# One block for both attention layers and the stage between them, with layer 1's first three iterations behind that stage

### What does this kernel compute?

```python
def _attn(q_in, ctx, Wq, bq, Wk, bk, Wv, bv, Wo, bo, ...):   # 16 heads of 16
    q, k, v = q_in @ Wq + bq, ctx @ Wk + bk, ctx @ Wv + bv  # layer 0: each W has + 2 * A @ B
    # layer 1: rotary position embedding on q and k
    attn = softmax(q @ k.T / sqrt(16))
    return (attn @ v) @ Wo + bo

def _ffn0(x):                       # the stage between
    real = x @ cos(theta + theta_noise)
    imag = x @ sin(phi + phi_noise)
    return sqrt(real * real + imag * imag)

x = x + _attn0(layernorm(x), ctx)
x = x + _ffn0(layernorm(x))
x = x + _attn1(layernorm(x), ctx)
x = x + _ffn1(layernorm(x))         # weights and activations rounded to 8 and 16 bits, gelu between two matmuls
```

### What was edited?

The blocks `start`, attention layer 0, `cos_sin_ffn` and attention layer 1 become one block, with one set of tiles (`Shared`), so that no engine waits for the others at the borders but by semaphores. `start` is taken apart: 8 tiles of x are loaded and their statistics taken first, the weights and the preparation of layer 0 come next, and the other 56 tiles are loaded after iteration -3 of layer 0 is issued and their statistics taken by VectorE after iterations -3 and -2. The stage between loads its matrices during layer 0's last iteration and works on them in it, keeps its tiles in those of the attention (`tr` is now one bank, `eo`, and not two), has its 32 iterations written out in place of a loop, and starts before layer 0's last three iterations (32, 33, 34), which stand before its steps -1, 1 and 3 (`DRAIN`). Layer 1's weights are loaded in this stage and prepared on GpSimd, TensorE and VectorE do their part of it after step 10, and the root and inverse for its normalisation are taken in four groups of eight sequences. On TensorE, ScalarE and VectorE layer 1's first three iterations (28, 29, 30) stand behind the stage's last step, 33 (`HEAD`); SyncE and GpSimd go through them in their own order. Layer 0's weights are split into high and low parts by VectorE (q, k) and GpSimd (v, o) together.

```diff
+class Shared:
...
+        self.prob = [sb(f"prob{j}", [P, NT, HJ, KT, S]) for j in range(2)]
...
+        self.s_bank = ps("s_bank", [P, 2, KT, S])
+        self.t_bank = ps("t_bank", [P, 2, KT, S])
+        self.eo = ps("eo", [P, KT, S])
+        self.misc = [ps(f"misc{j}", [P, KT, S]) for j in range(3)]
...
+    ctx_in = [kqr[:, j, :, :] for j in range(2)]
+    raw = {n: prob[layer][:, layer, j, :, :] for j, n in enumerate("qkvo")}
...
+    LOADED = (0, 8, 22, 36, 50, TILES)
...
+            xt = src["x"].rearrange("b (t p) f -> p (b t) f", p=P)
+            sp.dma_start(x_res[:, 0:LOADED[1], :], xt[:, 0:LOADED[1], :]).then_inc(sem["x_load0"], 16)
+            sp.dma_start(ident[:, :], src["ident"]).then_inc(sem["ident"], 16)
...
+    def sync_rest_of_x(sp):
+        xt = src["x"].rearrange("b (t p) f -> p (b t) f", p=P)
+        for j in range(1, 5):
+            sp.dma_start(x_res[:, LOADED[j]:LOADED[j + 1], :], xt[:, LOADED[j]:LOADED[j + 1], :]).then_inc(sem[f"x_load{j}"], 16)
...
+                        if rope and n <= lo + 1:
+                            sp.wait_ge(f_sem["pe_mm"], B)
+                            sp.wait_ge(f_sem["dve_x"], B)
...
+    def vector_statistics(dve, j):
+        dve.wait_ge(sem[f"x_load{j}"], 16)
+        count = LOADED[j + 1] - LOADED[j]
+        after(dve, sem["x_stats"], j)
+        for t in range(count):
...
-def start(core, x, x_res, stats, consts, src):
...
-def cos_sin_ffn(core, x_res, stats, consts, src):
...
+def cos_sin_ffn(sem, l_sem, tiles, x_res, stats, consts, src):
...
+    ang = tiles.kq[:, :, :, :]
+    noise = tiles.kqr[:, :, :, :]
+    cs = tiles.kqr[:, :, :, :].rearrange("p k j d -> p k (j d)")
+    xT = [flat(tiles.qst[1])[:, width * j:width * (j + 1)].rearrange("p (c k s) -> p c k s", c=2, k=KT) for j in range(2)]
...
+    tr = tiles.eo
+    ri = [bank[:, :, :, :].rearrange("p n t s -> p n (t s)") for bank in (tiles.s_bank, tiles.t_bank)]
...
+    def sync_begin(sp):
+        sp.wait_ge(l_sem["pool_low"], B)
+        sp.wait_ge(l_sem["pool_c"], B)
+        for j, (a, b) in enumerate((("theta", "theta_noise"), ("phi", "phi_noise"))):
+            sp.dma_start(ang[:, :, j, :], src[a].rearrange("(k p) o -> p k o", p=P)).then_inc(sem["load"], 16)
+            sp.dma_start(noise[:, :, j, :], src[b].rearrange("(k p) o -> p k o", p=P)).then_inc(sem["load"], 16)
...
+    def tensor_program(pe):
+        def step(i):
+            n, q = i + 1, (i + 1) % 2
+            if n < B:
+                pe.wait_ge(sem["act_xn"], n + 1)
+                if n == 0:
+                    pe.wait_ge(l_sem["act_eo"], 2 * B)
+                after(pe, sem["dve_xT"], n)
+                for k in range(KT):
                     for t in range(NT):
+                        ins = pe.transpose(tr[:, k, P * t:P * (t + 1)], xn[q][:, t, P * k:P * (k + 1)], ident[:, :])
+                ins.then_inc(sem["pe_xT"], 1)
+            n, q = i, i % 2
+            if 0 <= n < B:
+                if n == 0:
+                    pe.wait_ge(sem["cs"], 5)
+                    pe.wait_ge(l_sem["dve_s"], 16 * B)
+                    pe.wait_ge(l_sem["act_p"], 16 * B)
+                pe.wait_ge(sem["dve_xT"], n + 1)
+                after(pe, sem["act_sq"], n - 1)
...
+    def scalar_program(act):
+        def normalise(n):
+            act.wait_ge(sem["rstd"], 4 if 2 * n < early else 8)
+            if n == 0:
+                act.wait_ge(l_sem["pe_pv"], 4 * B - 2)
+            after(act, sem["pe_xT"], n - 1)
...
-        start(core, a["x"], x_res, stats, consts, a)
-        for layer in range(2):
-            scratch = {"r": nc.dram_tensor(f"r_scratch{layer}", [H * S], F32).ap(), "c": c_scratch}
-            w = {n[3:]: ap for n, ap in a.items() if n.startswith(f"L{layer}_")}
-            attention(core, layer, sem, w, x_res, stats, extent, consts, a, scratch)
-            if layer == 0:
-                cos_sin_ffn(core, x_res, stats, consts, a)
...
+            angles_at = min(me1[1] + 1, 15) if me1[0] == 0 else 1
+            DRAIN = {B: -1, B + 1: 1}
+            HEAD = {i: B + 1 for i in range(l1.first, last)}
+            BEGIN, EIGHT = 10, 8
+            def drains(j):
+                return [i for i in range(B, l0.end) if DRAIN.get(i, 3) == j]
+            def heads(j):
+                return [i for i, at in HEAD.items() if at == j]
+            def roots(j):
+                return [g for g in range(B // EIGHT) if EIGHT * (g + 1) + 1 == j]
+            block = shared.enter_context(nc.Block())
+            @block.sync
+            def _(sp):
+                l0_step, l1_step = l0.program[0](sp), l1.program[0](sp)
+                l0.begin[0](sp)
+                for i in range(l0.first, l0.end):
+                    if i == last:
+                        f0.begin[0](sp)
+                    l0_step(i)
+                    if i == l0.first + 1:
+                        sync_rest_of_x(sp)
+                l1.begin[0](sp)
+                for i in range(l1.first, l1.end):
+                    l1_step(i)
...
+            @block.tensor
+            def _(pe):
+                l0_step, l1_step, f0_step = l0.program[2](pe), l1.program[2](pe), f0.program[2](pe)
+                l0.begin[2](pe)
+                for i in range(l0.first, B):
+                    l0_step(i)
+                for j in range(f0.first, f0.end):
+                    for i in drains(j):
+                        l0_step(i)
+                    f0_step(j)
+                    if j == BEGIN:
+                        l1.begin[2](pe)
+                    for i in heads(j):
+                        l1_step(i)
+                for i in range(last, l1.end):
+                    l1_step(i)
+            @block.scalar
+            def _(act):
+                l0_step, l1_step, f0_step = l0.program[3](act), l1.program[3](act), f0.program[3](act)
+                l0.begin[3](act)
+                for i in range(l0.first, B):
+                    if i == 0:
+                        act.wait_ge(sem["x_stats"], 5)
+                        l0_root(act, rest)
+                    l0_step(i)
+                f0.begin[3](act)
+                f0_root(act, 0)
+                for j in range(f0.first, f0.end):
+                    for i in drains(j):
+                        l0_step(i)
+                    if j == 5:
+                        f0_root(act, 1)
+                    f0_step(j)
+                    if j == BEGIN:
+                        l1.begin[3](act)
+                    for g in roots(j):
+                        act.wait_ge(f_sem["dve_st"], EIGHT * (g + 1))
+                        l1_root(act, slice(2 * EIGHT * g, 2 * EIGHT * (g + 1)))
+                    for i in heads(j):
+                        l1_step(i)
+                for i in range(last, l1.end):
+                    l1_step(i)
+            @block.vector
+            def _(dve):
+                l0_step, l1_step, f0_step = l0.program[4](dve), l1.program[4](dve), f0.program[4](dve)
+                for j, (n, value) in enumerate((("eps", EPS), ("minus_magic", -MAGIC), ("magic", MAGIC))):
+                    dve.memset(consts[n][:, :], value).then_inc(sem["const_set"], 1)
+                dve.wait_ge(sem["const_set"], 3)
+                l0.begin[4](dve)
+                for i in range(l0.first, last):
+                    if i == 0:
+                        l0_inverse(dve, 1, rest)
+                    l0_step(i)
+                    if i == l0.first + 1:
+                        for j in (1, 2):
+                            l0_statistics(dve, j)
+                    if i == l0.first + 2:
+                        for j in (3, 4):
+                            l0_statistics(dve, j)
+                l0_step(last, angles_at, f0.begin[4])
+                f0_variance(dve, 0)
+                angle_parts(dve)
+                f0_inverse(dve, 0)
+                for j in range(f0.first, f0.end):
+                    for i in drains(j):
+                        l0_step(i)
+                    if j == 5:
+                        f0_variance(dve, 1)
+                        f0_inverse(dve, 1)
+                    f0_step(j)
+                    if j == BEGIN:
+                        l1.begin[4](dve)
+                    for g in roots(j):
+                        l1_inverse(dve, g, slice(2 * EIGHT * g, 2 * EIGHT * (g + 1)))
+                    for i in heads(j):
+                        l1_step(i)
+                for i in range(last, l1.end):
+                    l1_step(i)
```

More of the change, by code:

```diff
@@ L1 @@
 from contextlib import ExitStack
+from dataclasses import dataclass
 import numpy as np
@@ L31 @@
 TWO_PI = 2 * np.pi
+ROWS = 3 * HD
+HJ = HT // 2
+VS = HD + 1
+MR = 2 * HJ * KT * NT
 def after(eng, sem, value):
@@ L109, in attention @@
+def attention(core, layer, sem, f_sem, tiles, w, x_res, stats, extent, consts, src, scratch):
     nc = core.nc
     rope = layer == 1
[L111 to L148, removed]
@@ new lines, in attention @@
+    t_bank = [tiles.t_bank[:, j, :, :] for j in range(2)]
```

(73 more changed lines are left out.)

1155 lines of the change are left out of this document (584 added, 571 removed).

### What did one profiled run look like?

One profiled execution on the slowest core, in us unless ns is written; L12 is line 12 of the kernel. 1 busy time (PEld: TensorE's weight loads), 2 busy tenths in 40 slices (PEclk: granted clock), 3 DMA queues, 4 the chain that ended last, 5 costly groups with the idle time before them and its releaser, 6 DMA issues. The chain is left out here.

```text
span 1989.7 us, 39510 instructions
## 1 busy us (share of the span) xinstructions
PE 1665.4 (84%) x13992; PEld 1259.2 (63%) x13992; DVE 1316.0 (66%) x2605; ACT 1219.0 (61%) x2189; POOL 831.3 (42%) x664
## 2 busy tenths in 40 slices
PE   0799999999999948957889999999989848884987
PEld 0567767766666526845666666666666526663987
DVE  5367776767777626853666676676776635776986
ACT  0166666666666518933666666666666527885975
POOL 0334554545545210025466566566566212221432
PEclk9889999999999858975989999999999768997999
DMA  6456676666666410025766776666776413556775
GB/s 193 89 127 153 154 155 147 150 146 153 145 151 154 95 39 0 0 73 109 148 143 140 149 147 142 145 151 142 151 150 132 94 42 127 219 221 278 254 250 194
DMA packets 152462, 281.25 MB, mean 141 GB/s; under 512 B 39888, under 2 KB 66128, under 8 KB 144080
## 3 DMA queue, kind: packets, MB, share of 16 engines
q1 hardware_dynamic: 152288, 278.96, 56.2%
HBM read 89.99 MB, written 59.77 MB: 75 GB/s over the span
## 5 line engine op out<-in xcount | busy, mean ns | idle before, releaser
L585 DVE TENSOR_REDUCE L_negm<-L_s_bank 128x2 f32<-128x512 f32 x1024 | 666.0, 684 | 431.3 <-PE L_s_bank L403 423.2
L506 ACT ACTIVATE L_prob<-L_t_bank 128x512 f32<-128x512 f32 x1024 | 576.6, 601 | 262.3 <-PE L_t_bank L419 255.0
L403 PE MATMUL L_s_bank<-L_kst,L_qst 48*128 48x256 f32 x2048 | 466.9, 333 | 45.9 <-DVE L_negm L585 33.6
L419 PE MATMUL L_t_bank<-L_qst,L_kst 50*128 50x256 f32 x2048 | 453.0, 328 | 24.6 <-DMA L_qst<-L_mT 20.6
L403 PEld LDWEIGHTS L_s_bank<-L_kst,L_qst 48*128 48x128 f32 x2048 | 309.7, 198 | 198.9 <-DVE L_negm L585 92.0
L419 PEld LDWEIGHTS L_t_bank<-L_qst,L_kst 50*128 50x128 f32 x2048 | 302.0, 196 | 43.4 <-DMA L_qst<-L_mT 25.3
L487 PE MATMUL L_eo<-L_prob,L_vext 128*17 128x256 f32 x4096 | 261.2, 391 | 5.4 <-ACT L_prob L506 5.3
L297 POOL TENSOR_TENSOR L_kqr<-L_kqr,L_cs 128x1024 f32<-128x1024 f32 x32 | 75.6, 2361 | 265.1 <-DMA L_kqr<-L_kq 265.1
L1219 PE MATMUL G_acc<-G_w_out,G_hhl 128*128 128x256 f32 x1024 | 134.4, 292 | 43.0 <-DVE G_hhl L1188 43.0
L487 PEld LDWEIGHTS L_eo<-L_prob,L_vext 128*17 128x17 f32 x4096 | 105.5, 99 | 102.5 <-issue 9.8
L516 ACT ACTIVATE L_osb<-L_eo 128x512 f32<-128x512 f32 x128 | 76.5, 598 | 145.6 <-PE L_eo L487 145.6
(11 more groups left out here) (155 smaller groups left out, 2661.5 us busy)
## 6 DMA issues: line engine op xcount, KB each, us to landing
L_kst<-L_hl SPq DMA_DIRECT2D x384, 128.0 KB, 3.5
L_qst<-L_hl SPq DMA_DIRECT2D x384, 128.0 KB, 4.3
hidden_scratch<-G_hid SPq DMA_DIRECT2D x32, 1024.0 KB, 3.9
G_hid<-hidden_scratch SPq DMA_DIRECT2D x32, 1024.0 KB, 7.4
c_scratch<-L_cT SPq DMA_DIRECT2D x32, 512.0 KB, 2.8
L_rb<-r_scratch SPq DMA_DIRECT2D x64, 256.0 KB
L_cT<-c_scratch SPq DMA_DIRECT2D x32, 512.0 KB, 3.3
L_kqr<-L_kq SPq DMA_DIRECT2D x64, 256.0 KB, 4.9
```

What stands on the lines that cost most here:

```text
L403: mm = pe.matmul(s_bank[k % 2][:, t, :], qst[n % 2][rows, j, t, P * qt:P * (qt + 1)], kst[n % 2][rows, j, t, :], start=True, stop=True)
L419: mm = pe.matmul(t_bank[k % 2][:, t, :], kst[n % 2][rows, j, t, P * kt:P * (kt + 1)], qst[n % 2][rows, j, t, :], start=True, stop=True)
L506: act.activation(prob[h][:, kt, j, :, :], t_bank[k % 2][:, :, :], ACT.Exp, scale=HD ** -0.5).then_inc(sem["act_p"], 1)
L585: dve.tensor_reduce(negm[:, h, 0, :].rearrange("p (j t q) -> p j t q", j=HJ, t=KT)[:, j, :, qt], s_bank[k % 2][:, :, :], AX.X, ALU.max, ne ...
```

### What were the times without the change?

| what | us |
|---|---|
| median of three executions (1990.53 to 1996.17) | 1995.51 |
| the profiled execution's own time | 1991.47 |
| its span in the profile | 1989.7 |
| TensorE busy over the span | 1665.4 (84%) |
| VectorE busy | 1316.0 (66%) |
| ScalarE busy | 1219.0 (61%) |
| GpSimd busy | 831.3 (42%) |
| `start` block, to the first instructions of attention layer 0 | 0 to 42.3 |
| attention layer 0, to the first load of `cos_sin_ffn` | 42.3 to 733.1 |
| `cos_sin_ffn`, to the first load of attention layer 1 | 733.1 to 864.6 |
| last matmul of `cos_sin_ffn` ends | 859.5 |
| TensorE busy from 713 to 740, 740 to 750, 750 to 758 | 6.38, 0.00, 4.59 |
| TensorE busy from 758 to 860, at a granted clock of 0.99 | 101.48 |
| DMA rate from 5 to 25, from 30 to 40 (GB/s) | 348 to 353, 0 |

### What was expected?

TensorE and VectorE bound the kernel inside stages, but chains of waits bound it at three borders, where TensorE idles. Terms: 32 + 23 + 13 - 3 - 8 = 57 us gained, so 1938 us, range 1917 to 1960.

### Faster or slower?

New time over old: 0.9699, so faster.

The changed kernel takes 1935.25 us, median of four executions (1930.19 to 1938.88); the kernel before 1995.84 (1990.53 to 1997.49). The ratio is 0.9699, with a 95% interval from 0.9669 to 0.9729: 60.6 us less, and faster.

A forecast was written before the change was run, and what follows sets the result against it.

The forecast's parts named there:

- The start: Layer 0's start: weights loaded with x bring the first score maximum from 84.74 to near 53, 32 us gained.
- The first border: Layer 0 to the stage between: angles done earlier, second product still behind layer 0's last output projection; 23 us gained.
- The second border: Stage between to layer 1: with weights ready, first projection starts near 866, not 879.10; 13 us gained.
- Given back in the stage: Stage between: single transpose bank costs 3 us in all; groups of roots and layer 1's preparation some 8 us.
- The rival: Stage's 32 steps: single bank and mixed orders add 2.3 us serial wait each, about 2009 us; chance of slower 0.02.

### Why was the prediction right on the total, and where its terms were off?

**The main cause.** The kernel is 60.6 us faster because TensorE stands idle for less time at three borders between blocks: the start, the border between layer 0 and the stage behind it, and the border between that stage and layer 1. The two traces, each cut into segments at like marks on either side of a border, show 32.0, 29.6 and 13.7 us gained there, 75.3 in all, of which 6.4 are given back inside the stage. Taking each part back alone showed the same: the old start cost 21.8 us (1957.03 against 1935.25; 27.3 in its segment), the old serial border behind layer 0 cost 23.1 (1958.38; 29.4 in its segment), and layer 1's weights and preparation behind the stage cost 11.9 (1947.13; 14.3 in its segments). Together these three are 56.8 of the 60.6 us by medians, and 71.0 by segments, against 75.3 - 6.4 = 68.9 gained in them. The medians give less than the segments because the attention bodies between the borders differ from trace to trace (below). The busy time of TensorE is the same (1665.4 and 1666.2 us).

**The total.** Forecast before the result were 1938 us and 57 us less; measured were 1935.25, 60.6 less by the medians, and 57.9 less in the profiled spans. The mechanism at each border was right; that the sum fits to 1 us of the spans is luck, since its errors stand against each other: 6.6 us too little for the first border, 4.6 too much given back in the stage, 0.7 at the second border and 0.4 behind it, against 11.4 us in the attention bodies, which the forecast left out.

**The start, forecast 32 us: 32.0.** The step was that layer 0's first score maximum would come near 53 and not at 84.74, behind about 24 us of statistics that VectorE still has to take. It came at 52.71, right behind the last copy of statistics at 52.62; VectorE was on them from 28.27, and the scores had been ready since 47.2. With all statistics ahead of the weights it came at 79.99, so the order of the loads and statistics is the cause, and the gain isn't given back in the iterations behind it. Two small terms were off without effect: the first rows were transposed at 25.80 and not near 29, and VectorE's statistics came to about 27 us in all (3.6 for the first 8 tiles, 23.8 for the other 56) and not 32.

**The first border, forecast 23 us: 29.6.** The border runs from layer 0's last copy of attention outputs (713.24 before) to the products of the stage between. The mechanism was right: the first product came 10.43 us behind that copy (42.05 before), forecast was about 10, and the second stood behind the last output projection. The size was off. The forecast gave no working for its 23 us; they come out if the new kernel's second product, put near 732, is taken from the old kernel's first (755.29). But the old kernel's second product started 5.28 us after its first, at 760.57, since the first ran at about half the full clock (granted 0.52 from 755 to 760, and 5.08 us for its twelve matmuls), and the new kernel's second ran at full clock (2.98). The like marks, second product to second product, are 47.3 and 17.75 us behind the copy. Most of the other 1.3 us is that the output projection came 15.66 us behind the copy, where 17 were forecast (730 against 713). Neither of the border's two chains carries it alone: with layer 0's last iterations ahead of the stage the segment took 10.0 us more, with the angles loaded only behind the last copy 12.4, and with all of layer 0 first and only then the angles, as before, 29.4.

**The second border, forecast 13 us: 13.7.** The step was that with layer 1's weights prepared inside the stage its first projection could follow the last product at once. It follows by 5.9 us and not 19.6. With layer 1's weights held back it was 24.7 and the kernel 11.9 us slower. The latency from there to the first maximum stayed at 29.9 us, as forecast.

**Given back in the stage, forecast 3 + 8 us: 6.4.** The single bank for transposes was put at 0.1 us a step, 3 in all, from a slack of 0.4 us between VectorE's low part, the bank's last reader, and the next product. The bank is written again by the transposes ahead of that product, and in the kernel before they started 0.05 us behind the low part's end (785.82):

```profile
785.87 0.60 PE L724 MATMUL F_tr<-ident,F_xn 128*128 128x128 f32 x4
```

Yet the term measured nothing in undisturbed steps: they are 3.21 us in both kernels, as the low part now ends 0.37 us ahead of the transposes (754.02 and 754.39). VectorE's step no longer has the copy of statistics that took 0.16 us (at 785.74 before), and the low part starts 1.39 us ahead of the product and not 1.07. In three late steps TensorE waited for the low part, but the product needs it too, so the bank's share is at most 0.36 us in each. The preparation of layer 1 took 3.07 us in one step and the square roots for the normalisations, taken by groups, about 1.3, less than the 8 put down for them. Another 2.2 us, which the forecast had not, came in two steps where layer 0's last iterations and GpSimd's work on layer 1's weights stand beside the stage. With layer 1's weights held back until the stage was over, these two steps took 3.21 and 3.93 us in place of 3.87 and 4.78: 1.5 of the 2.2 us go with that work on the weights, and 0.7 with layer 0's last iterations.

**Left out: the attention bodies, 11.4 us slower.** The code of the iterations between the borders is nearly the same, and yet layer 0's body (from its first score maximum to its last copy of attention outputs) took 4.7 us and layer 1's (from its first maximum to the last stage) 6.7 us longer. In layer 1 it stands in TensorE's busy time, at a lower clock. Windows of the two kernels, from its first maximum to the first load of the last stage (from:to, us, busy us and instructions of TensorE, weight loads, VectorE, ScalarE, GpSimd, then the granted clock, DMA share and GB/s), the kernel before:

```profile
909.02:1628.00 718.98, 643.31 (x5808) 463.23 (x5807) 469.38 (x926) 441.54 (x885) 403.31 (x246) 0.91 0.63 134
```

and the changed one:

```profile
844.82:1570.50 725.68, 649.53 (x5808) 470.28 (x5807) 469.38 (x926) 441.13 (x884) 403.92 (x246) 0.89 0.62 133
```

The same 5808 matmuls are busy 6.2 us longer, at a granted clock of 0.89 and not 0.91. In layer 0 the last copies of the sequences are 17.8 to 19.4 us apart, except for three gaps of 20.8 to 22.2 us before and four after (in other places), and the last four sequences took 78.2 and 80.6 us. Two neighbouring sequences of layer 0 in the changed kernel, and three stretches of 2 us around the border of the two, in windows with the same columns:

```profile
248.00:266.20 18.20, 16.57 (x177) 11.90 (x177) 13.49 (x28) 12.43 (x26) 8.59 (x9) 0.99 0.67 154
266.20:288.40 22.20, 21.57 (x193) 16.51 (x193) 13.54 (x28) 12.43 (x26) 10.67 (x11) 0.86 0.58 129
262.00:264.00 2.00, 2.00 (x17) 1.54 (x19) 1.60 (x5) 1.57 (x4) 1.16 (x1) 1.00 0.93 173
264.00:266.00 2.00, 0.63 (x8) 0.42 (x8) 1.88 (x4) 1.80 (x4) 1.86 (x3) 0.95 0.41 118
266.00:268.00 2.00, 1.70 (x7) 1.57 (x7) 0.57 (x2) 0.00 (x0) 1.53 (x3) 0.50 0.82 307
```

Here one iteration of the same code takes 18.20 us at a clock of 0.99 and the next 22.20 at 0.86. Around the place where it fell, TensorE was busy in 0.63 of 2.00 us (264 to 266), waiting for the row L_yhl. Timeline of the changed kernel at that place:

```profile
266.30 0.55 PE L465 MATMUL L_misc<-L_bohl,L_pick 128*128 128x256 f32 x1 [1.67 <-POOL L_yhl L412]
...
266.65 1.48 PE L467 MATMUL L_misc<-L_wo,L_yhl 128*128 128x256 f32 x6
```

The kernel before has the same pair, in other sequences. Its windows:

```profile
393.31:411.96 18.65, 16.62 (x178) 12.07 (x178) 13.63 (x28) 12.41 (x26) 9.34 (x10) 0.99 0.68 154
411.96:434.14 22.18, 21.66 (x193) 16.57 (x195) 13.56 (x28) 12.42 (x26) 10.40 (x11) 0.85 0.58 128
```

So such dips belong to both kernels. In the six kernels that took a part back or moved it, layer 0's body took 624.0 to 633.7 us and layer 1's 720.0 to 725.4, whichever part was taken back: layer 0's took 633.1 with the old border behind it, 633.7 with its last iterations ahead of the stage, and 624.0 with the old start. No part of the change was shown to cause these 11.4 us; why layer 1's body lay above the old 719.0 in all seven kernels with this block structure stays open. A guess that no run isolates is that the loads of its first iterations now lie behind the stage: the first transposed scores come 25.6 us behind layer 1's first maximum and not 22.8, and 25.5 to 26.3 in the other six.

**The rival.** The strongest way to a slower kernel was that the single bank and the mixed orders of work put a serial wait of 2.3 us into each of the stage's 32 steps, which would have made about 2009 us. The undisturbed steps, unchanged at 3.21 us, rule it out.

### What carries over to other kernels?

Between two blocks on which all engines wait for one another, write down the chains that begin there (loads, preparation, the last unit's way through all engines) and start each as soon as its own inputs and tiles are free; here three borders of 85, 47 and 20 us became 53, 18 and 6. Price a border by like marks on either side of the change, the second product against the second product, and take back both of its chains together as well as one by one, because one chain hides part of the other (here 10.0 and 12.4 us one by one, 29.4 together). A load moved later in a program isn't later if nothing holds the engine that issues it: with the angles' load one iteration further back in SyncE's program it still went out 12 us ahead of the copy that it was meant to follow.

### What did the runs show of the hardware?

TensorE's clock fell within an idle time of 1.67 us, in a stretch with 0.63 of 2.00 us busy (rows above, 264 to 266), and was granted at 0.50, the level of 1.2 GHz, from 266 to 268. There six matmuls of 128 x 256 took 1.48 us; at the full level of 2.4 GHz they take 0.87 (granted 1.00 from 701 to 703). Timeline of the changed kernel:

```profile
701.74 0.87 PE L467 MATMUL L_misc<-L_wo,L_yhl 128*128 128x256 f32 x6
```

The sequence at whose border it fell took 4 us longer than the one before. The Trainium skill, "TensorE: Matmul & The Clock Gate", in "What's actually happening", calls the throttled state the default, which activity releases, with levels of 1.2 and 2.4 GHz. The trace agrees: 1.48 and 0.87 us, and at the first border the mean granted clock is 0.50 before the change (727 to 731), behind 11 us of idle, and 1.00 after it (700 to 704), where a product runs just ahead.

An addition on VectorE took 1.68 us beside one on GpSimd, and 0.68 alone. Timeline of the changed kernel, both of them with two inputs in SBUF, and the same line 9 us later:

```profile
707.58 1.29 POOL L327 TENSOR_TENSOR L_wk<-L_prob,L_wk 128x512 fp32r<-128x512 f32 x1
707.74 1.68 DVE L879 TENSOR_TENSOR L_prob<-L_prob 128x512 f32<-128x512 f32 x1
...
716.29 0.68 DVE L879 TENSOR_TENSOR L_prob<-L_prob 128x512 f32<-128x512 f32 x1
```

GpSimd's ends at 708.87, VectorE's 0.55 us after it. The Trainium skill, "SBUF — State Buffer", in "Who interferes with whom", says that the port pair which VectorE and GpSimd share is the only source of contention and an exclusive lock, and that a VectorE instruction with two inputs in SBUF contends with a GpSimd instruction that reads SBUF. The trace agrees: VectorE's addition, 1.68 us long, ends 0.55 us behind GpSimd's end, within the 0.68 that it takes alone. The longer addition ended at 709.42, and ScalarE, next in the chain, waited for it; that step of the stage was 0.67 us longer than the others. With layer 1's weights held back, so that GpSimd stood idle there, the same addition took 0.69 us and that step 3.21, like the others; layer 0's last iterations stood where they stand in the changed kernel. So the 0.67 us of this step go with GpSimd's work.
